# Depthwise sum on one engine, three-buffered level sums, an earlier residual copy, a third Mamba state's B product on GpSimd, and routing by two bits a round

## The edit

- `depthwise`: ACT no longer scales the taps into SBUF. DVE does it in one scalar_tensor_tensor that reads the taps from PSUM and adds them to `dw_h`; the bias (qw column 9) is added once to the edge rows. PE waits for DVE's sum instead of ACT's evacuation.
- `level_sums`: three load buffers instead of two, the levels written straight to where they are kept (no copy), no loop registers.
- `mamba`: state 3 joins states 7 and 15 in OWN, so that its B row comes by DMA and POOL makes its product; `mb_B` has three rows and 672 KB a load instead of 448. PE's projection gives one more row. The residual `xres` is double (lower and upper 64 partitions), and x0 of the next image is copied while the fifth chunk of this one is at hand, not when its second chunk is.
- `route_tokens`: two bits a round instead of one. The weights stand four times on 128 partitions, each quarter tries another of the candidates, PE adds up how many passed, and DVE takes that sum as the two bits. 16 rounds instead of 32, unrolled.

```diff
@@ -243,7 +243,8 @@
                 for part in range(3):
                     load(S.xpbc[32 * part:32 * part + 32, :], A["L1_conv_x_proj_w"][16:48, :])
                 load(S.xpbc[96:112, :], A["L1_conv_x_proj_w"][32:48, :])
-                load(S.xpbc[112:114, :], A["L1_conv_x_proj_w"][16:32, :].rearrange("(g k) c -> k g c", k=8)[7])
+                load(S.xpbc[112:113, :], A["L1_conv_x_proj_w"][19:20, :])
+                load(S.xpbc[113:115, :], A["L1_conv_x_proj_w"][16:32, :].rearrange("(g k) c -> k g c", k=8)[7])
                 load(S.xpdt[:, :], A["L1_conv_x_proj_w"][0:16, :])
                 load(S.dtw[:, :], A["L1_conv_dt_proj_w"])
                 load(S.alog[:, :], A["L1_conv_A_log"])
...
@@ -617,6 +618,8 @@
                     r = rows[:, (1 if i == 0 else 0):(2 if i == 2 else 3), max(1 - j, 0):SIDE - max(j - 1, 0)]
                     s.on(v.tensor_scalar(r, r, wd[:, tap:tap + 1], None, ALU.add))
                     s.done(v)
+                s.on(v.tensor_scalar(rows[:, :, :], rows[:, :, :], S.qw[:, 9:10], None, ALU.add))
+                s.done(v)
                 s.on(v.tensor_copy(S.dw_edge[:, 0, :], rows[:, 0, :]))
                 s.on(v.tensor_copy(S.dw_edge[:, 1:SIDE - 1, :],
                                    rows[:, 1:2, :].to_broadcast([P, SIDE - 2, SIDE])))
...
@@ -696,11 +699,7 @@
                                  scale=S.qx[:, 1:2]).then_inc(lev, 1)
 
                 def finish(t, half, b):
-                    for c in range(NCH):
-                        a.wait_ge(sum_r, two_back(t, c, NB) + 1)
-                        a.wait_ge(acc, NCH * t + c + 2)
-                        a.activation(tt[:, c % NB, :], pI[c % NB][:, 0:CH], ACT.Identity, bias=S.qw[:, 9:10],
-                                     scale=scale).then_inc(t_r, 1)
+                    pass
 
                 pairs(a, prepare, finish)
 
...
@@ -714,6 +713,12 @@
                         v.wait_ge(hs_r, u)
                     v.tensor_scalar(xp[:, b, 1:SIDE + 1, 1:SIDE + 1], ku[:, :].rearrange("p (i j) -> p i j", i=SIDE),
                                     zero, None, ALU.subtract).then_inc(xp_r, 1)
+
+                def add_taps(t, b, c):
+                    v.wait_ge(acc, NCH * t + c + 2)
+                    v.wait_ge(f_r, NCH * t + c + 2)
+                    v.scalar_tensor_tensor(ht[:, b, cols(c)], pI[c % NB][:, 0:CH], scale, ht[:, b, cols(c)], ALU.mult,
+                                           ALU.add).then_inc(sum_r, 1)
 
                 def finish(t, half, b):
                     v.wait_ge(stored[b], 16 * half + 1)
...
@@ -724,14 +729,8 @@
                                                S.dw_edge[:, ROWS * c:ROWS * c + ROWS, :].rearrange("p i j -> p (i j)"),
                                                ALU.mult, ALU.add).then_inc(f_r, 1)
                         if c > 0:
-                            v.wait_ge(t_r, NCH * t + c + 1)
-                            v.wait_ge(f_r, NCH * t + c + 1)
-                            v.tensor_tensor(ht[:, b, cols(c - 1)], ht[:, b, cols(c - 1)], tt[:, (c - 1) % NB, :], ALU.add)\
-                                .then_inc(sum_r, 1)
-                    v.wait_ge(t_r, NCH * t + NCH + 1)
-                    v.wait_ge(f_r, NCH * t + NCH + 1)
-                    v.tensor_tensor(ht[:, b, cols(NCH - 1)], ht[:, b, cols(NCH - 1)], tt[:, (NCH - 1) % NB, :], ALU.add)\
-                        .then_inc(sum_r, 1)
+                            add_taps(t, b, c - 1)
+                    add_taps(t, b, NCH - 1)
                     v.wait_ge(sum_r, NCH * t + NCH + 1)
                     v.tensor_reduce(S.ext[:, bass.ds(t, 1)], ht[:, b, :], AX, ALU.max).then_inc(red, 1)
                     v.tensor_reduce(S.ext[:, bass.ds(S.NP + t, 1)], ht[:, b, :], AX, ALU.min, negate=True).then_inc(red, 1)
...
@@ -766,7 +765,7 @@
                         t = 2 * k + b
                         pe.wait_ge(xp_r, t + 2)
                         for c in range(NCH):
-                            pe.wait_ge(t_r, two_back(t, c, NB) + 1)
+                            pe.wait_ge(sum_r, two_back(t, c, NB) + 1)
                             for tap in range(9):
                                 i, j = tap // 3, tap % 3
                                 mm = pe.matmul(pI[c % NB][:, 0:CH], S.dw_diag[:, tap, :],
...
@@ -786,47 +785,47 @@
 def level_sums(nc, S, tag, src_pairs, qp, keep):
 
 
-    loaded, free, lev, junk_s = (S.counts(f"{tag}_loaded", 2), S.count(f"{tag}_free"), S.count(f"{tag}_levels"),
-                                 S.count(f"{tag}_summed"))
+    NB = 3
+    lev, summed = S.sem(f"{tag}_levels"), S.sem(f"{tag}_summed")
+    loaded = S.sems(f"{tag}_loaded", NB)
     with ExitStack() as ctx:
-        ht = ctx.enter_context(nc.sbuf_tensor(f"{tag}_h", [P, 2, HW], F32))
-        ku = ctx.enter_context(nc.sbuf_tensor(f"{tag}_k", [P, 2, HW], U8))
+        ht = ctx.enter_context(nc.sbuf_tensor(f"{tag}_h", [P, NB, HW], F32))
         junk = ctx.enter_context(nc.sbuf_tensor(f"{tag}_junk", [P, 2, HW], BF16))
-        start_counts(nc, S)
+        ku = ctx.enter_context(nc.sbuf_tensor(f"{tag}_k", [P, 2, HW], U8)) if keep is None else None
+
+        def levels(t):
+
+            return ku[:, t % 2, :] if keep is None else keep[:, t, :]
+
+        def after(eng, sem, n):
+
+            if n > 0:
+                eng.wait_ge(sem, n)
+
         with nc.Block() as block:
             @block.sync
             def _(sp):
-                with sp.Fori(0, S.NP // 2) as k:
-                    for b in range(2):
-                        sp.wait_ge(free, 2 * k + b + 2)
-                        sp.dma_start(ht[:, b, :], S.pair(src_pairs, 2 * k + b)).then_inc(loaded[b], 16)
+                for t in range(S.NP):
+                    after(sp, lev, t - NB + 1)
+                    sp.dma_start(ht[:, t % NB, :], S.pair(src_pairs, t)).then_inc(loaded[t % NB], 16)
 
             @block.scalar
             def _(a):
-                a.sem_inc(free, 2)
-                with a.Fori(0, S.NP // 2) as k:
-                    for b in range(2):
-                        t = 2 * k + b
-                        a.wait_ge(loaded[b], 16 * k + 17)
-                        a.wait_ge(junk_s, t + 2)
-                        a.activation(ku[:, b, :], ht[:, b, :], ACT.Identity, bias=qp[:, 3:4],
-                                     scale=qp[:, 1:2]).then_inc(lev, 1)
-                        a.wait_ge(lev, t + 2)
-                        a.sem_inc(free, 1)
+                for t in range(S.NP):
+                    if keep is None:
+                        after(a, summed, t - 1)
+                    a.wait_ge(loaded[t % NB], 16 * (t // NB + 1))
+                    a.activation(levels(t), ht[:, t % NB, :], ACT.Identity, bias=qp[:, 3:4], scale=qp[:, 1:2]).then_inc(lev, 1)
 
             @block.vector
             def _(v):
-                v.sem_inc(junk_s, 2)
-                with v.Fori(0, S.NP // 2) as k:
-                    for b in range(2):
-                        t = 2 * k + b
-                        v.wait_ge(lev, t + 2)
-                        v.wait_ge(junk_s, t + 2)
-                        v.tensor_scalar(junk[:, b, :], ku[:, b, :], 1.0, None, ALU.mult, ALU.add,
-                                        accum_out=S.ksum[:, bass.ds(t, 1)])
-                        if keep is not None:
-                            v.tensor_copy(keep[:, bass.ds(t, 1), :].rearrange("p a n -> p (a n)"), ku[:, b, :])
-                        v.drain().then_inc(junk_s, 1)
+                for t in range(S.NP):
+                    v.wait_ge(lev, t + 1)
+                    after(v, summed, t - 1)
+                    v.tensor_scalar(junk[:, t % 2, :], levels(t), 1.0, None, ALU.mult, ALU.add, accum_out=S.ksum[:, t:t + 1])\
+                        .then_inc(summed, 1)
+                v.drain().then_inc(summed, 1)
+                v.wait_ge(summed, S.NP + 1)
 
 
 def pointwise(nc, S, h2_pairs):
...
@@ -912,7 +911,7 @@
 
     T = NCH * N_ST
     G, TT = NCH * S.B, NCH * N_ST * S.B
-    OWN = (7, 15)
+    OWN, LISTED = (3, 7, 15), (7, 15)
     NOWN, OWN_AHEAD, OWN_DECAY = 2, 5, 2
     NDA, AHEAD = 7, 4
     NDB, B_AHEAD = 4, 2
...
@@ -973,6 +972,10 @@
         pB = [ctx.enter_context(nc.psum_tensor(f"mb_pB{i}", [P, 512], F32)) for i in range(NDB)]
         block = ctx.enter_context(nc.Block())
 
+        def side(b):
+
+            return slice(C * (b % 2), C * (b % 2) + C)
+
         def cols(c):
             return slice(CH * c, CH * c + CH)
 
...
@@ -1016,12 +1019,13 @@
             def keep(b):
 
                 sp.wait_ge(x0_r, NCH * (b + 1))
-                after(sp, stored, 16 * b)
-                sp.dma_start(xres[:, :], x0[0:C, :]).then_inc(xres_in, 16)
+                after(sp, stored, 16 * (b - 1))
+                after(sp, xres_in, 16 * b)
+                sp.dma_start(xres[side(b), :], x0[0:C, :]).then_inc(xres_in, 16)
 
             def store(b):
                 sp.wait_ge(added, NCH * b + NCH)
```

(195 more changed lines are left out.)

9 lines of the change are left out of this document (removed).

## What the kernel has to compute

```python
def _L0_conv_ref(...):
    h = qconv2d(x, dw_w, dw_b, stride=1, padding=1, groups=Cin)     # depthwise 3x3, 8-bit levels
    h = jax.nn.relu(range_bn(h, bn1_w, bn1_b))                      # needs the mean of the levels
    h = qconv2d(h, pw_w, None, stride=1, padding=0, groups=1)
    h = jax.nn.relu(range_bn(h, bn2_w, bn2_b))
...
def _L1_conv_ref(...):            # added to its input: x = x + _L1_conv_ref(_gn(x), ...)
    dt, Bm, Cm = jnp.split(dbc, [DT_RANK, DT_RANK + D_STATE], axis=-1)
    deltaA = jnp.exp(jnp.einsum('bld,dn->bldn', delta, A))
    deltaBu = jnp.einsum('bld,bln,bld->bldn', delta, Bm, u)
    def step(state, inp):
        dA, dBu, c_t = inp
        state = dA * state + dBu
        y = jnp.einsum('bdn,bn->bd', state, c_t)
        return (state, y)
...
def _L2_ffn_ref(...):             # k = 1568 of 3136 tokens, kk = 1567 of them processed
    weights = (jnp.einsum('bsd,do->bso', x, wr) + br)[..., 0]
    _, idx = jax.lax.top_k(weights, k)
    sel_idx = idx[:, :kk]
```

## Where the time went without the edit

| | |
|---|---|
| time, median of 3 | 12111.29 us (12109.84 to 12114.19) |
| profiled execution | 12112.33 us, span 12110.6 us |
| busy shares of the span | PE 82%, DVE 74%, ACT 60%, POOL 61%; granted PE clock 0.941 |
| depthwise, about 190 to 600 us | the same L729 addition starts at 396.75 and at 422.49, one pair of images later: 25.7 us a pair |
| level sums, first pass | ACT L812 idle 56.5 us before its 16 levels, 42.0 of it for the loads `hs_h`; DVE copies the levels in 28.6 us (L828) |
| Mamba, about 1050 to 7110 us | chunks of about 27 us; DVE's gate L1274 waits 71.5 us, 29 times |
| routing, about 8000 to 8200 us | only DVE works |

### Profiler output for the unedited kernel

How to read it: one execution, slowest core, us unless ns; L and a number is a source line. 1 busy time by engine, 2 the same in 40 slices (tenths; PEclk the granted TensorE clock), 3 DMA queues, 4 the chain that set the end, 5 groups by cost and what they waited for, 6 DMA issues and landing times. The chain is left out here.

```text
span 12110.6 us, 151066 instructions
## 1 busy us (share of the span) xinstructions
PE 9901.6 (82%) x43935; PEld 4099.9 (34%) x43935; DVE 8979.5 (74%) x12311; ACT 7320.5 (60%) x12613; POOL 7375.6 (61%) x6570
## 2 busy tenths in 40 slices
PE   2734888888888888888888889938988868888888
PEld 1311333333333333333333345522345532222222
DVE  7976999999999999999999965563244434444444
ACT  1365666676676766667666657724555545555555
POOL 2403888888888888888888865612222224444445
PEclk9867999999999999999999999979988879999999
DMA  3345555554555545554555432215411124545445
GB/s 137 118 167 190 171 168 171 176 175 168 173 173 176 171 168 175 176 168 168 173 173 176 167 104 93 94 38 192 160 50 47 44 61 113 121 116 126 117 115 118
DMA packets 301756, 1692.36 MB, mean 140 GB/s; under 512 B 43746, under 2 KB 108399, under 8 KB 251759
## 3 DMA queue, kind: packets, MB, share of 16 engines
q1 hardware_dynamic: 296580, 1681.87, 43.2%
q10 hardware_dynamic: 4394, 1.13, 0.0%
HBM read 1440.40 MB, written 216.76 MB: 137 GB/s over the span
## 5 line engine op out<-in xcount | busy, mean ns | idle before, releaser
L1446 POOL TENSOR_TENSOR mb_hC<-mb_state,mb_C 128x448 f32<-128x448 f32 x3584 | 4021.4, 1134 | 809.1 <-DVE mb_state L1267 786.3
L1374 PE MATMUL mb_pY<-mb_hC,ident 128*128 128x448 f32 x7168 | 3265.5, 541 | 0.5 <-POOL mb_hC L1446 0.4
L1267 DVE TENSOR_TENSOR_SCAN mb_state<-mb_dA,mb_state,mb_pB 128x448 f32<-128x448 f32 x2688 | 3034.3, 1134 | 1.0
L1150 ACT ACTIVATE mb_dA<-mb_delta,Aneg 128x448 f32<-128x448 f32 x3136 | 1970.5, 657 | 465.8 <-DVE mb_delta L1242 410.6
L1251 DVE TENSOR_TENSOR mb_pB<-mb_pB,mb_du 128x448 f32<-128x448 f32 x3136 | 1909.8, 609 | 9.3 <-PE mb_pB L1365 8.0
L2654 POOL TENSOR_TENSOR me_t<-me_t,me_y 128x448 f32<-128x448 f32 x896 | 1049.5, 1171 | 1225.9 <-DVE me_y L2643 1225.9
L1365 PE MATMUL mb_pB<-mb_bc,sel_bc 96*128 96x448 bf16 x3136 | 1112.5, 355 | 632.3 <-DVE mb_state L1267 628.3
L2544 ACT ACTIVATE me_hid<-me_pH,moe_b 128x448 f32<-128x448 f32 x1792 | 1032.7, 630 | 921.3 <-PE me_pH L2490 920.9
L1374 PEld LDWEIGHTS mb_pY<-mb_hC,ident 128*128 128x128 f32 x7168 | 1370.8, 191 | 382.1 <-issue 267.5
L2643 DVE SCALAR_TENSOR_TENSOR me_y<-me_pY,moe_b,me_cwide 128x448 f32<-128x448 f32 x896 | 611.7, 683 | 1141.4 <-PE me_pY L2499 1118.8
L1365 PEld LDWEIGHTS mb_pB<-mb_bc,sel_bc 96*128 96x128 bf16 x3136 | 300.9, 96 | 2278.0 <-issue 2138.3
(11 more groups left out here) (496 smaller groups left out, 16104.2 us busy)
## 6 DMA issues: line engine op xcount, KB each, us to landing
mb_C<-mamba_c SPq DMA_DIRECT2D x896, 896.0 KB, 4.4
me_cwide<-expert_weights SPq DMA_DIRECT2D x224, 896.0 KB, 10.1
mb_B<-mamba_c SPq DMA_DIRECT2D x224, 448.0 KB, 3.7
xe_x<-in_x_dram SPq DMA_DIRECT2D x16, 1568.0 KB, 6.5
dw_x<-in_x_dram SPq DMA_DIRECT2D x16, 1568.0 KB, 9.1
h_conv<-dw_h SPq DMA_DIRECT2D x16, 1568.0 KB, 6.1
hs_h<-h_conv SPq DMA_DIRECT2D x16, 1568.0 KB, 7.1
h_pointwise<-pw_h SPq DMA_DIRECT2D x16, 1568.0 KB, 5.1
```

Of the source, the lines that this page charges most:

```text
L1150: a.activation(dA[:, k % NDA, :], delta[:, g % 2, :], ACT.Exp, scale=S.Aneg[:, n:n + 1]).then_inc(exp_r, 1)
L1267: v.tensor_tensor_scan(h[:, n, :], *terms, h[:, n, CH - 1:CH] if g % NCH > 0 else 0.0, ALU.mult, ALU.add)\
L1374: pe.matmul(pY[:, 0:CH], S.ident[:, :], prod[:, J % NPR, :], start=False, stop=(n == N_ST - 1)).then_inc(y_r, 1)
L1446: g_eng.tensor_tensor(prod[:, J % NPR, :], h[:, n, :], cs[:, n, :], ALU.mult).then_inc(prod_r, 1)
```

## Forecast, written ahead of the run

Four stages run one after another, so savings add; Mamba, the largest, is bound by VectorE (DVE). 114 + 50 + 131 + 72 + 44 = 411 us off 12111 gives 11700 us, range 11630 to 11810.

## Timing with the edit

The kernel now needs 0.98% less time.

| | before | after |
|---|---|---|
| time, median of 4 runs | 12110.57 us (12100.06 to 12114.19) | 11992.04 us (11977.11 to 12001.31) |
| ratio after/before | | 0.9902, 95% interval 0.9885 to 0.9920 |
| profiled execution, span | 12110.6 us | 11994.8 us |

What follows compares the result with a forecast made beforehand.

Steps and rivals of the forecast that it cites:

- Moving state 3's B product to GpSimd: Mamba: the multiply leaves VectorE, saving 0.51 us in 224 chunks, 114 us; GpSimd stays under VectorE at about 93%.
- its rival: Mamba: GpSimd takes over the pace, the single B buffer stalling it 2.7 us a chunk, 605 us more; chance 0.02.
- The residual's copy: Mamba: VectorE's gate waits 71.5 us in 29 images; the earlier copy of x0 should give back about 50.
- The depthwise stage: Depthwise: the addition becomes a PSUM form; a pair of images falls from 25.7 to 17.5 us, saving 131 us.
- Routing: Routing: sixteen rounds of about 6.1 us replace 32 of 5.39, saving 74 us, 72 after the longer setup.
- Level sums: Level sums: a third buffer brings a pair from about 6.1 to 4.7 us, 22 us in each of two passes, 44.

## Afterwards

### Why the prediction was wrong: the third state's saving was counted on VectorE alone

**What decided the outcome.** The change gained 118.5 us of a forecast 411. Moving state 3's B product to GpSimd, forecast at -114 us, cost time: with that state alone given back to TensorE and VectorE, and everything else of the change kept, the kernel took 11823 us against 11992, and 12111 before. The step that failed is "GpSimd stays under VectorE at about 93%, so one multiply less a chunk is 114 us less". GpSimd did stay under VectorE (88.6% against 96.7% busy), and that did not decide the time: three other things did.

**1. The B load came too late.** The one buffer of the wide B rows is free only once state 15's product is made, and with state 3 in the list it is needed again four steps later instead of eight. In the fifth chunk of each image two image loads go ahead of it, in the second a store. GpSimd then waited 253 us for that load over Mamba, up to 9.3 us at once, and so delayed TensorE's sums and VectorE's gate (its product of the summed states with z) behind them. With state 3's row loaded first and double-buffered the wait fell to 6 us and the kernel took 11842 us, 150 less. The prediction named this as its rival, at 605 us more and at a chance of 0.02; it was real, at a quarter of that size. All that was read for GpSimd was its average load, where the queue of transfers ahead of this load should have been read: the landing time of this load already had a maximum of 13.8 us in the trace of the kernel before, harmless there with eight steps of room.

**2. TensorE did less and ran slower.** Without state 3's spread matmul TensorE waited once for 1.82 us where it waits for 1.00 and 0.47 us with it, and in the next 7 us its granted clock was 0.53, that is mostly at 1.2 GHz, with the pair of matmuls at 1.70 us instead of 0.92. At 89% busy TensorE had little room for that, and the gate waited for its sums. Giving it the matmul back, with a result nobody reads, took the kernel from 11992 to 11916 us. That matmul waits for a scan of VectorE and splits the long wait, so the run does not tell whether the work or the split helped. This step was absent from the prediction, which took TensorE's relief as free. Half clock appeared 97 times (621 us) between 1500 and 6500 us, 24 times before and never with two states on GpSimd and the residual copied early. Of the 24 before, 23 came at TensorE's wait for the residual copy, one in an image. A long wait alone does not explain a drop: with state 3's row loaded early 217 waits above 1.5 us went with 62 drops, in the changed kernel 188 with 97.

**3. GpSimd's products hold up VectorE's small operations longer.** With both cures, the early load and the unused matmul, the kernel took 11759 us: state 3 on GpSimd is then worth 64 us, not 114, at 92.4% busy for GpSimd, which is the share forecast. The difference is in a few operations on one or two columns per image. The longest, a scaling, ends 0.02 us after the end of one of GpSimd's products of 1.13 us: with two states on GpSimd after 0.8 us, with both cures after 2.7 us in 24 of 31 images, when two further products have passed. GpSimd's products follow each other without a gap there in both kernels; what differs is during which of them the scaling comes. Start to start these operations take 0.60 us a chunk instead of 0.37, or 51 us in all. In the changed kernel they take 0.72 us. Of that 0.18 is a single operation behind GpSimd's stall, which took 0.02 where the stall was removed and 0.16 where it was kept and the unused matmul was added.

**The residual's copy: right in mechanism, too small.** The forecast was 50 of the gate's 71.5 us of waiting. With two states on GpSimd Mamba took 5985 us against 6077 before, 92 less: the whole gate wait of 71.5 us, and some 19 us in the chunk after it (26.2 us instead of 26.8). The clock no longer drops ahead of that chunk, but no run shows that this is the cause.

**The depthwise stage: right in mechanism, too large (80 us for 131).** The addition from SBUF to SBUF was held for 5 us beside GpSimd's additions, and in the PSUM form it keeps its 0.67 us beside them. By the Trainium skill (SBUF — State Buffer, "SBUF: two separate sides") VectorE and GpSimd contend for one pair of ports under an exclusive lock held for the whole instruction, and VectorE needs it with two SBUF inputs; the traces agree, with 5.47 us beside GpSimd's 5.9 us addition and 0.61 us alone, and with 0.67 us for the form that reads PSUM. The mis-sized term is the pair of images: 19.7 us measured, 17.5 forecast, 25.7 before. TensorE was taken as the pace at full clock, but neither engine sets it alone. This is the turn from one pair to the next in the timeline of the kernel after:

```profile
402.10 0.68 DVE L728 SCALAR_TENSOR_TENSOR dw_h<-dw_pB,dw_c,dw_edge 128x448 f32<-128x448 f32 x1 [1.02 <-PE dw_pB L779]
...
406.32 2.98 PE L771 MATMUL dw_pI<-dw_xpad,dw_diag 128*128 128x448 f16 x9 [1.96 <-DVE dw_h L720]
406.39 3.42 DVE L735 TENSOR_REDUCE ext<-dw_h 128x3136 f32 x1
```

VectorE waits 1.0 us at a time for TensorE's box sums towards the end of a pair, and TensorE waits 1.96 us at the start of the next, because the tap banks are now freed by VectorE; the first taps after that take 2.98 us instead of 1.89, at a granted clock of 0.75 from 404 to 410 us. The last pair gained nothing either, since GpSimd had ended by then: it took 16.6 us before and 19.8 after.

**Routing: right.** A round of routing takes 5.77 us (7961.9 to 8048.5 in 15 steps; 6.1 forecast). Sixteen of them instead of 32 of 5.39 us gained 80 us, and the longer setup took 6 back instead of the 2 forecast: 74 us for 72.

**Level sums: right in mechanism, near in size by luck.** The forecast let a pair of images fall from 6.1 to 4.7 us. In the first pass it took 5.46 us before (622.0 to 703.9 in 15 steps) and 3.77 after (542.1 to 598.7), so both terms were too high, and the errors nearly cancel. The two passes gained 50 us for 44, and the pointwise stage between them, which the table counts with them, the other 7. With three buffers the loads of the first pass move 378 GB/s instead of 289.

Left open: how the 150 us divide between the late gate itself, the clock that fell behind GpSimd's stall and the lengthened small operations, as one edit changed them together; and what decides how many of GpSimd's products the small operations have to let pass.

### What to carry to other kernels

Before moving work to an engine with room, follow the buffers of its new operands: who frees them, how many steps later they are needed again, and which transfers stand ahead in the same queue; a share of 88% says nothing about that. Treat relief of TensorE as a cost to be checked where it is nearly full: one wait of 1.82 us cost more here than the two of 1.00 and 0.47 us with the matmul between them. And measure the saving in the state that remains after the cure: two repairs brought the third state from a loss of 169 us to a gain of 64.

### What the runs showed of the hardware

- A wait of TensorE of 1.8 us inside a stretch that is otherwise busy was followed by about 7 us at half clock; an unused matmul of 0.19 us start to start, which split that wait into 1.00 and 0.41 us, made the kernel 76 us faster. Where no wait from 1500 to 6500 us was above 1.19 us, there was no half clock; with no wait above 2.1 us, but 217 above 1.5, there were 62 spells of it.
- VectorE's scaling of 64x2 float32 took 0.16 us while GpSimd was idle. Beside GpSimd's products of 1.13 us, which followed each other without a gap, it ended 0.02 us after the end of one of them: of the one that was running when it started (0.5 to 1.1 us), or of a later one (2.2 to 2.7 us in most images with three states on GpSimd), so it could be held for longer than one of GpSimd's instructions. A 128x1 scaling next to it kept 0.15 us throughout, and a 128x1 product of two SBUF operands took 1.06 us.
